# The second layer's last output rows in blocks of 32 and 5 partitions, and the rows of ones set by GpSimd

### What is the reference?

```python
h = tok(x)                                  # [32, 37, 192]
h = layernorm(h + L0_attn(h))               # low-rank q/k/v, 12 heads
h = layernorm(h + L0_ffn(h))                # soft mixture: 64 slots, 192 -> 768 -> 192 per slot
h = layernorm(h + L1_attn(h))               # differential attention: out1 - exp(lambda) * out2
h = layernorm(h + L1_ffn(h))                # the part below
# L1_ffn: 8 segments, 64 small experts each, the best 4 by score
z = einsum('nd,sdr->nsr', x, P); scores = einsum('nsr,smr->nsm', z, C)
topv, topi = top_k(scores, 4);   w = softmax(topv)
hid = gelu(einsum('nsr,nskrh->nskh', z, W1[topi]) + b1[topi])
comb = sum_k w_k * (hid_k @ W2[topi] + b2[topi])
out = gelu(comb.reshape(n, 128) @ G1 + g1b) @ G2 + g2b
```

### What was edited?

The store of a quad is issued as four DMAs, 32 and 5 partitions for each half of the tile, and the counts that wait for them are doubled (64 per quad). The memset of the rows of ones leaves `mlp_dve` and goes to `l1_pool`, behind `stage(0)` and `pool_rstd(L0, QUADS)` and ahead of step 0. It waits for layer 0's last expert products and for the power just issued, and GpSimd waits for the memset before it goes on. ScalarE's wait for the memset becomes one for the last `h3_all` sum.

```diff
@@ l1_pool
             pool.wait_ge(s_ct, QUADS)
             stage(0)
             pool_rstd(pool, L0, QUADS)
+
+            pool.wait_ge(s_fo, GROUPS)
+            pool.wait_ge(L0["rstd"], QUADS + 1)
+            pool.memset(zs[6 * SR:ZR, :, :], 1.0).then_inc(s_set, 1)
+            pool.wait_ge(s_set, 1)
             steps(pool, step)
@@ mlp_act
             act.wait_ge(s_zc, 3)
-            act.wait_ge(s_set, 1)
+            act.wait_ge(s_h3, QUADS)
@@ mlp_dve
-
-            dve.memset(zs[6 * SR:ZR, :, :], 1.0).then_inc(s_set, 1)
@@ last_dve
-                    dve.wait_ge(s_out[q % 2], 32 * (q // 2))
+                    dve.wait_ge(s_out[q % 2], 64 * (q // 2))
@@ last_sync
                 for e in range(2):
-                    sp.dma_start(out[q, e], normed[q % 2][64 * e:64 * e + T, :, :]).then_inc(s_out[q % 2], 16)
+                    for a, b in ((0, 32), (32, T)):
+                        sp.dma_start(out[q, e, a:b], normed[q % 2][64 * e + a:64 * e + b, :, :]).then_inc(s_out[q % 2], 16)
             for u in range(2):
-                sp.wait_ge(s_out[u], 32 * (QUADS // 2))
+                sp.wait_ge(s_out[u], 64 * (QUADS // 2))
```

### What did one profiled run look like?

The page is one execution under the profiler, slowest core; times in us unless marked ns, Lnnn a source line. Parts: engine busy times, 40 slices in busy tenths (PEclk is TensorE's granted clock), DMA queues, the critical chain, the costliest instruction groups (busy, mean ns, idle before and its releaser), DMA issues.

```text
span 1054.2 us, 19852 instructions
## 1 busy us (share of the span) xinstructions
PE 810.4 (77%) x6882; PEld 460.3 (44%) x6882; DVE 562.6 (53%) x1563; ACT 367.6 (35%) x785; POOL 98.4 (9%) x133
## 2 busy tenths in 40 slices
PE   6899999668677777729998897542799899899930
PEld 4567777553233333316766665211333333233310
DVE  4455656530000000025676867888587588677850
ACT  0313222203111111103334333233587587677700
POOL 0020201012322000000010110133000000000010
PEclk9786959558778788868898989665699999989975
DMA  8410000006999888686000000452200000000000
GB/s 311 188 36 1 35 0 0 1 1 218 373 387 405 338 354 356 270 160 84 1 2 1 0 1 1 139 80 44 60 2 1 2 1 1 2 1 1 1 13 23
DMA packets 24822, 102.56 MB, mean 97 GB/s; under 512 B 3359, under 2 KB 14563, under 8 KB 20531
## 3 DMA queue, kind: packets, MB, share of 16 engines
q1 hardware_dynamic: 23702, 98.37, 27.6%
q0 software_dynamic: 1056, 3.44, 1.0%
HBM read 93.08 MB, written 5.07 MB: 93 GB/s over the span
## 4 chain that ended last, share of the span: by engine, by line
PE 62%; DVE 14%; DMA 11%; issue 6%; SPq 2%; ACT 2%; POOL 1%; DVEq 0%; ACTq 0%; POOLq 0%
DMA stream<-in_fc_dram 8%; PE P L1440 7%; PE P L1415 7%; PE P L1424 7%; PE P L353 6%; PE P L1089 5%; PE P L415 4%; PE P L388 3%; PE P L399 3%; PE P L728 2%; PE P L733 2%; PE P L739 2%; PE P L757 2%; PE P L370 2%; PE P L1433 2%
## 5 line engine op out<-in xcount | busy, mean ns | idle before, releaser
L1584 DVE TENSOR_TENSOR work<-work,P 128x396 f32<-128x396 f32 x384 | 193.1, 562 | 65.3 <-PE P L1424 45.3
L1511 ACT ACTIVATE work<-P 128x396 f32<-128x396 f32 x384 | 178.5, 500 | 57.3 <-PE P L1415 56.9
L1415 PE MATMUL P<-stream 99*128 x384 | 129.4, 340 | 12.1 <-ACT work L1511 10.4
L1424 PE MATMUL P<-early,middle 96*128 x384 | 129.8, 339 | 0.6 <-DVE work L1584 0.6
L799 DVE COPY work<-P 128x768 f32<-128x768 f32 x16 | 15.3, 958 | 160.1 <-PE P L747 160.1
L1440 PE MATMUL P<-work 128*32 128x396 f32 x768 | 84.6, 508 | 0.0
L1415 PEld LDWEIGHTS P<-stream 99*128 99x128 bf16 x384 | 37.8, 98 | 100.5 <-ACT work L1511 54.2
L784 ACT ACTIVATE work<-P 128x768 f32<-128x768 f32 x16 | 13.0, 811 | 173.1 <-PE P L739 173.1
L728 PE MATMUL P<-stream,slot_sel 4*128 4x384 f32 x64 | 34.7, 676 | 47.3 <-DMA stream<-in_fc_dram 47.3
L584 POOL TENSOR_SCALAR work<-work 101x4 f32<-101x4 f32 x16 | 3.7, 229 | 700.0 <-DVE work L574 700.0
L1089 PE MATMUL P<-early 128*37 128x192 f32 x384 | 53.9, 361 | 10.1 <-DMA early<-in_patches_dram 7.1
(11 more groups left out here) (210 smaller groups left out, 1208.0 us busy)
## 6 DMA issues: line engine op xcount, KB each, us to landing
stream<-in_fc_dram SPq DMA_DIRECT2D x16, 2304.0 KB
stream<-in_fc_dram SPq DMA_DIRECT2D x16, 1536.0 KB
stream<-in_fc_dram SPq DMA_DIRECT2D x16, 768.0 KB
early<-stream SPq DMA_DIRECT2D x36, 99.0 KB, 2.3
early<-in_patches_dram SPq DMA_DIRECT2D x4, 888.0 KB, 5.1
stream<-w_dram SPq DMA_DIRECT2D x6, 512.0 KB
work<-in_w_dram SPq DMA_DIRECT2D x1, 2048.0 KB, 8.2
stream<-z_dram SPq DMA_DIRECT2D x6, 297.0 KB, 10.0
```

What stands on the lines that cost most here:

```text
L1415: pe.matmul(P[:, n % 3, 0:TC], w1s[:, seg, i * 128:(i + 1) * 128], zs[:, seg, ds(it * TC, TC)], start=True, stop=True).then_inc(s_u1, 1)
L1424: pe.matmul(P[:, 3 + n % 3, 0:TC], gate_sel[:, c, :], ws[:, 2 * seg + hh, ds(it * TC, TC)], start=True, stop=True).then_inc(s_bc, 1)
L1511: act.activation(act_out[:, n % 4, :], P[:, n % 3, 0:TC], ACT.Gelu_apprx_tanh).then_inc(s_ua, 1)
L1584: dve.tensor_tensor(gated[:, n % 8, :], act_out[:, n % 4, :], P[:, 3 + n % 3, 0:TC], ALU.mult).then_inc(s_ug, 1)
```

### How long did it take before?

| what | us |
|---|---|
| median of three runs | 1058.68 |
| the profiled execution's own time | 1055.97 |
| its span, first to last instruction | 1054.2 |
| PE busy | 810.4 (77%) |
| DVE busy | 562.6 (53%) |
| ACT busy | 367.6 (35%) |
| POOL busy | 98.4 (9%) |

### What did the forecast say?

The bound was taken to be one DMA engine's packets in the last part and VectorE's memset at the routing's start. Savings of 24.9 and 3.6 us less a 7.8 us stall took 1058.7 to 1038.0, range 1028.6 to 1040.0.

### Faster or slower?

Run time went down by 2.7%.

The changed kernel takes 1031.43 us (median of 4 runs, 1025.75 to 1039.18) against 1059.24 us for the kernel before (4 runs, 1057.67 to 1061.05). The ratio is 0.9734, interval 0.9681 to 0.9787, so 28 us less, between 23 and 34. Two later comparisons of the same two kernels gave 0.9766 (0.9716 to 0.9815) and 0.9812 (0.9761 to 0.9864). All 16 runs of the changed kernel together have a median of 1033.4 and reach from 1025.8 to 1047.0; the 39 of the kernel before have 1057.7. All ratios leave out the runs more than 1.5% above the fastest of their kernel; the medians hold every run. The prediction was 1038.0, with 1028.6 to 1040.0 as its range; rival A's 1030.2 lies in that range too, so the time alone does not tell the two apart. The profiled execution took 1032.49, span 1030.6, so it is compared with 1055.97 and 1054.2.

A forecast was written before the change was run, and what follows sets the result against it.

The forecast's parts named there:

- rival A: At VectorE's four scalings: no stall, they go first or the memset does not hold them; 1030.2 us, chance 0.31.
- One engine of sixteen was the bound: Last part: each 37-partition store lies on one DMA engine, 148 packets at 32.7 ns, 4.84 us a store.
- Part 1: Last part: stores in blocks of 32 and 5 spread over engines, span end at 1029.3 against 1054.2, 24.9 us less.
- What is late next: Last part: scalings no longer wait for stores; from one scaling to the next 4.29 + 0.04 us.
- Part 2: Routing's start: without the memset on VectorE the split starts at 667.43 instead of 671.07, 3.6 us less.
- Part 3, GpSimd's own time: From about 472: the memset takes 8.1 us on GpSimd, and the stage(1) behind it still comes in time.
- Part 3, the stall of 7.8 us: At 472: the memset holds VectorE's scalings until it ends, whether first or behind the first scaling; 7.8 us more.
- the near tie: At 472: scalings released at 472.04, memset starting about 472.08, so the scalings might go first; no separate size.
- The sum: Whole kernel: the three parts together take 20.7 us off the median of 1058.7, giving 1038.0.
- Range: Whole kernel: 1028.6 to 1040.0 us, with 0.5 us for the runs' scatter at the lower end.
- Rivals B and C: B: slow memset of 21 us with the stall, 1051, chance 0.03; C: blocks stay on one engine, 1063, chance 0.04.

The follow-up runs named there:

- memset_only: The changed kernel without its store edits: only the memset moves to GpSimd, stores stay at 37 partitions; 1062.28 us, ratio 1.0021 to the kernel before.
- after_again: The changed kernel timed once more, nothing altered; 1032.56 us, ratio 0.9766 to the kernel before.
- ones_behind: The changed kernel with GpSimd's memset waiting until VectorE's four scalings are done; 1030.34 us, ratio 0.9747 to the kernel before.
- rows_36: The changed kernel with the memset ahead of the second layer's norm factors and stores in blocks of 36 and 1 partitions; 1030.17 us, one run.
- after_third: The changed kernel timed again, nothing altered; 1038.02 us, ratio 0.9812 to the kernel before.
- ones_mid: The changed kernel with GpSimd's memset moved into the middle of the first attention quad; 1027.81 us, ratio 0.9717 to the kernel before.
- blocks_only: The kernel before with only the stores in blocks of 32 and 5, memset still on VectorE; 1032.99 us, ratio 0.9762 to the kernel before.

### Why was the prediction right or wrong, point by point?

- **One engine of sixteen was the bound: right, and shown.** One completion packet for each store of 37 partitions, 21 for each pair of 32 and 5, and the time moved by 25.2 us with this part alone. A store took 4.88 us by the trace, where 4.84 was worked out.
- **Part 1, 24.9 us less: right.** It was 25.4. The issues take 0.33 us, not my 0.49, and from the last scaling's end to the span's end there are 3.45 us, not 4.2. The block of 5 spreads over five engines; I had priced it for one.
- **What is late next: right.** The scalings follow at 4.2 to 4.5 us, where 4.33 was worked out.
- **Part 2, 3.6 us less: right, a little small.** 4.1 in this profile, 3.5 to 4.1 in most others (3.5 in memset_only, 4.1 in after_again), 2.6 in ones_behind and 2.0 in rows_36. The difference is mainly the z product: its twelve matmuls took 6.77 us in the kernel before at a granted clock of 0.62, 6.17 in the changed kernel at 0.68, and 7.63 and 8.26 in the last two, so it is a matter of the clock and not of the edit.
- **Part 3, GpSimd's own time: right.** 8.01 us against 8.1, from the casts' slope; `stage(1)` ended at 480.6.
- **Part 3, the stall of 7.8 us: right.** 7.9 in the stretch. The first scaling was held too, in all five profiles with the memset there (8.2 us in four, 4.26 with half the columns). That it would come out so was not known: the prediction priced both orders alike, and the near tie stood against it in rival A. Rival A falls: its 1030.2 was closer to the first median than my 1038.0, yet no profile shows its mechanism. One row that I held against it was misread: the reduction from 65.57 took 0.55 us, to 66.12, which is 0.20 us behind the copy's end at 65.92 and not at it, and the same kind takes 349 to 549 ns over its 16 times. It shows little of a hold.
- **The sum.** Forecast -20.7; the steps measured give 7.9 - 4.1 - 25.4 = -21.6, the profile -23.6. The rest is 1.5 us in the attention, 0.4 in the expert products and 0.15 before the stall, where the edit changes nothing that the views show, so these 2 us are luck. The first median lies 28 us lower, later comparisons 25 and 20. So the forecast of the mechanism holds, and its time lies near the upper end of what was measured.
- **Range.** It allowed 0.5 us for scatter. The changed kernel's runs have a spread of 21 us over 16 runs. This is the term that was too small.
- **Rivals B and C fall:** the memset is not slow, and the blocks spread.

**Open: the scatter.** The attention stretch from L344 took 177.8 to 182.5 us in nine profiles and 189.4 to 190.9 in four. The four are memset_only, after_third, ones_behind and ones_mid, all with an 8 us memset beside or ahead of the attention; among the nine are the changed kernel's first two profiles, with the same memset. The granted clock goes with the length: 0.94 and 0.91 against 0.84 and 0.85. The difference lies in one place. In the four the granted clock falls to its lower level (0.50, which is 1.2 GHz) about 19 us behind L344 and stays there for about 37 us. In eight of the nine it first falls 37 to 38 us behind L344, for 7 to 10 us, and in after_again not before 79 us. In ones_mid, where L344 begins at 469.86, the rows around the fall are (columns as above):

```profile
485.00:488.00 3.00, 1.67 (x18) 1.04 (x16) 2.90 (x6) 1.31 (x3) 0.00 (x0) 1.00 0.76 85
489.00:492.00 3.00, 2.72 (x30) 1.90 (x31) 1.71 (x3) 1.14 (x2) 0.00 (x0) 0.50 0.07 27
492.00:500.00 8.00, 8.00 (x55) 4.92 (x56) 4.90 (x14) 1.14 (x2) 7.87 (x1) 0.50 0.00 1
```

The memset began at 492.13, when the clock was already down, and neither ones_mid nor ones_behind had the pause of TensorE. So in ones_mid neither the memset nor the pause brought the clock down. What does, and why all four are kernels with the memset there, stays open; it may be chance.

### What carries over to other kernels?

Count the partitions of a DMA before its bytes: 37 partitions on one engine took 4.88 us a store, and with the same bytes as 32 and 5 only the last quad's store was left on the path; the number of short packets in the queue's row tells how many engines were at work. An idle engine is not a free place for an instruction: a GpSimd memset of 8 us beside a VectorE tensor_scalar from SBUF to SBUF cost nearly its whole length on the path (7.9 us), and none of it in a gap of both engines, 20 us earlier. Look for that pair in the timeline of the kernel before, where a short copy and a stretched scaling already showed the price.

### What did the runs show of the hardware that was not expected?

- A VectorE instruction whose record began 0.09 us ahead of the memset's was held until the memset's end (8.22 us). So the order of the two records' starts does not tell which instruction is held; how exact a start is to 0.09 us, no run shows.
- VectorE's memset has a record of 7.98 us, yet 10.0 us lie between the instruction ahead and the one behind: in both profiles with it there (before, blocks_only) 2.04 us without a shown wait stand in front. On GpSimd the same memset has a record of 8.01 us, 0.12 us behind its predecessor and 0.07 ahead of its successor. Whether the 2.04 us are the memset's own was not tried.
- 36 partitions and one partition with four rows left 16 short packets a pair of stores. With 12 engines for the 36, the one partition used four; the count shows the sum, the split rests on the rule.
